# Emptying the second depthwise convolution's PSUM banks by ACT and DVE side by side, and taking DVE's running extremes by pairs of steps

## The chip, the core and the metric

The kernel runs on one core of one Trainium2 chip. The metric is the device time of one execution in microseconds (us). The engines are TensorE (PE), VectorE (DVE), ScalarE (ACT), GpSimd (POOL) and SyncE (SP, which issues most DMAs). Memory on the chip is SBUF (128 partitions) and PSUM (128 partitions, eight banks; PE writes its results there).

## What is computed

The input x is 8 images of 128 channels with 192 x 192 pixels, f32. Four convolutions follow each other: depthwise 3x3, pointwise 1x1, depthwise 3x3, pointwise 1x1. Each input and each weight is first quantised with one scale for the whole tensor, and that scale comes from the largest absolute value of the tensor:

```python
def fake_quant(x, bits):
    qmax = float(2 ** (bits - 1) - 1)
    scale = jnp.maximum(jnp.max(jnp.abs(x)) / qmax, 1e-08)
    q = jnp.clip(jnp.round(x / scale), -qmax - 1.0, qmax) * scale
    return x + jax.lax.stop_gradient(q - x)
y = qconv(x, w1, b1, groups=C, pad=1)      # 3x3, each channel by itself
y = qconv(y, p1, pb1, groups=1, pad=0)     # 1x1
y = jax.nn.relu(y)
y = qconv(y, w2, b2, groups=C, pad=1)      # 3x3: "the second conv" of this document
y = qconv(y, p2, pb2, groups=1, pad=0)
return jax.nn.relu(y) + x
```

So each convolution must be finished over all images, and its extremes known, before the next can start.

## The kernel before

There are five stages, one after the other, because of these whole-tensor scales. Stage 1 reads x for its largest value. Stage 2 is the first 3x3 convolution; its integer results go to the DRAM tensor `ints1`. Stage 3 does the first pointwise product for its extreme value alone. Stage 4 quantises `ints1` again, does the pointwise product, the ReLU and the second 3x3 convolution, stores int16 results in `ints2`, and keeps their running maximum and minimum. Stage 5 does the last pointwise product from `ints2`, adds x and writes the output.

The change is in stage 4. An image has 192 rows. A **step** is 8 rows (24 steps an image, 192 in all), a **chunk** is 4 steps (6 chunks an image). For step k:

- PE `pointwise` (L860): 4 matmuls into PSUM banks 0 to 3, from the quantised half chunk `half_f16`;
- ACT `relu4` (L762): one instruction from the four banks 0 to 3 into the image ring `rows2`;
- PE `depthwise` (L849, called by `conv4`): 144 small matmuls from the ring into banks 4 to 7;
- ACT `evac` (L690, called by `act_step4`): one instruction that empties the banks 4 to 7 into the int16 buffer `stage2[c % 3]` of the chunk (three such buffers);
- once per chunk, SP `store` (L266): 4 DMAs from `stage2` to `ints2`, and one load of a coming chunk of `ints1` (L287).

PE's order is `pointwise(k)`, then the convolution of step k-2, and so on. `conv4` waits until the banks 4 to 7 are emptied of the step before (L906), and until the ReLU of step k-1 is there. ACT's order is `relu4(k)`, then `evac(k-2)`. DVE's order for a chunk (`dve_chunk4`) is: `quant4` of the first half of the next chunk (L620), `highest` over the whole chunk before (L505, 6144 elements), `quant4` of the second half, `lowest` over the chunk before (L508). `highest` and `lowest` are elementwise: `acc2[0] = max(acc2[0], stage2)`, `acc2[1] = min(acc2[1], stage2)`. A `pointwise` of an even step waits for its `quant4` (L914). POOL copies two padding rows of the ring per chunk (L396, L403); the convolution of a chunk's last step waits for one of them (L905), that of its first step for the other.

After the last step, DVE takes the last chunk's `highest` and `lowest`, and `conv_max` (L532) folds `acc2` (L540, L544) and ends in the scale for stage 5 (up to L653). Stage 5's first instruction of DVE (L611) also needs `ints2` back from DRAM: SP waits for the stores (L331), then issues the loads (L333, by the helper L287).

Engine programs are in order: whatever stands behind a waiting instruction on its engine waits too. Within stage 4, the first image, the middle six (a hardware loop) and the last image are written separately for ACT and DVE; PE has its first and last steps outside its loop.

Of the kernel before, what the change touches and what calls it, by code (L numbers as in the profile page):

```python
# [15 lines left out]
NT = 4  # L16
# [9 lines left out]
def separable_convs(nc, x, dw_w, dw_q, dw_b, dw_bq, pw_w, pw_b, eyes, out):  # L26
# [25 lines left out]
    NS = NB * NSTEP  # L52
    WE = 1024
# [12 lines left out]
    with ExitStack() as ctx:  # L66
# [64 lines left out]
        acc2 = [view(ACC2_AT + k * YW, YW, I16) for k in range(2)]  # L131
        X5_AT = ACC2_AT + 2 * YW
# [74 lines left out]
        p4_evac = sem("p4_evac")  # L207
# [23 lines left out]
        def _(sp):  # L231
# [29 lines left out]
            def store(i, c, ints, stage, stored, evac, head_evac):  # L261
                sp.wait_ge(evac, NSTEP * i + (SPC * c + SPC + head_evac))
# [7 lines left out]
            def chunk2(i, c, last=False):  # L270
# [5 lines left out]
                store(i, c, ints1, stage1, p2_stored, p2_evac, HEAD2_EVAC)  # L276
# [33 lines left out]
            def chunk4(i, c, last=False):  # L310
# [4 lines left out]
                store(i, c, ints2, stage2, p4_stored, p4_evac, HEAD4_EVAC)  # L315
# [93 lines left out]
        def _(dve):  # L409
# [213 lines left out]
            def dve_chunk4(i, c, first=False, last=False):  # L623
                ahead = (i, c + 1) if c + 1 < NCH else (i + 1, 0) if not last else None
                before = (i, c - 1) if c else (i - 1, NCH - 1) if not first else None
                begin = first and c == 1
# [4 lines left out]
                if ahead:  # L631
                    quant4(*ahead, 1)
                if before:
                    lowest(before[1], stage2, acc2, p4_stats, begin)

            quant4(0, 0, 0)
            quant4(0, 0, 1)
            for c in range(NCH):
                dve_chunk4(0, c, first=True)
            with dve.Fori(1, NB - 1) as i:  # L640
                for c in range(NCH):
                    dve_chunk4(i, c)
            for c in range(NCH):
                dve_chunk4(NB - 1, c, last=True)
# [32 lines left out]
        def _(act):  # L677
# [88 lines left out]
            def act_step4(i, k, first=False):  # L766
# [3 lines left out]
                elif not first:  # L770
                    evac(i - 1, k - LAG4 + NSTEP, 4, stage2, p4_conv, p4_stored, p4_stats, p4_evac)
# [195 lines left out]
```

## Time and profile before

| | us |
|---|---|
| median of 3 runs | 2816.97 (2815.64 to 2817.55) |
| the profiled execution, its own time | 2826.07 |
| span of the profiled execution | 2824.3 |
| DVE busy in the span | 1845.6 (65%) |
| ACT busy | 1469.1 (52%) |
| PE busy | 1401.4 (50%) |
| DMA, GB/s over the span | 344 |

The span goes from the first to the last instruction of the profiled execution. "Busy" is the time in which an engine executes; waits are not in it. A releaser is what ended an idle time: "[0.57 <-ACT arena L690]" says that the engine sat idle for 0.57 us and that the ACT instruction of line 690 released it. Times in rows are in us from the span's start. Stage 4 reaches from about 1246 to 1945 us.

### The profile page before, as it was taken

The numbers are of one execution on the slowest core, as the hardware profiler recorded it, in microseconds if no ns is written. First come the engines' busy times: TensorE is split into PE (matmuls) and PEld (weight loads), VectorE is DVE, ScalarE is ACT, GpSimd is POOL, SyncE is SP. The second block draws the span as 40 slices with busy tenths as digits, with TensorE's granted clock in tenths as the row PEclk, the third lists the DMA queues.
The fourth block names the chain that finished last, engine by engine and source line by source line (L and its number), as shares of the span: only waits on it lengthen the run. The fifth ranks groups of instructions, "written<-read, shape, count | busy, mean of one in ns | idle before, by whom it ended". The sixth has DMA issues, their size and how long they took to land.

```text
span 2824.3 us, 106438 instructions
## 1 busy us (share of the span) xinstructions
PE 1401.4 (50%) x48482; PEld 829.2 (29%) x48482; DVE 1845.6 (65%) x1185; ACT 1469.1 (52%) x995; POOL 105.1 (4%) x175
## 2 busy tenths in 40 slices
PE   0000067777676577767777777774322322222322
PEld 0000045555454322225555555552100100011110
DVE  8999968777676799966666666665544444444444
ACT  0000056665555588868888888884433333333332
POOL 0000011111110000000000000000000000000000
PEclk9999999999899799989999999997566565555555
DMA  9999989999999777757888888887999999999999
GB/s 397 426 426 427 426 298 406 414 391 366 357 372 357 233 291 286 286 220 199 225 224 224 224 225 225 225 270 237 425 430 430 429 430 429 430 430 429 430 429 403
DMA packets 131503, 972.74 MB, mean 344 GB/s; under 512 B 15248, under 2 KB 15504, under 8 KB 64656
## 3 DMA queue, kind: packets, MB, share of 16 engines
q1 hardware_dynamic: 117648, 821.35, 78.9%
q10 hardware_dynamic: 13824, 151.00, 12.6%
q8 instruction: 16, 0.26, 0.0%
q14 instruction: 15, 0.12, 0.0%
HBM read 670.31 MB, written 301.99 MB: 344 GB/s over the span
## 4 chain that ended last, share of the span: by engine, by line
DMA 37%; PE 22%; SPq 15%; issue 9%; ACT 8%; DVE 7%; DVEq 0%; ACTq 0%; POOL 0%
DMA arena<-ints 23%; PE psum L849 13%; DMA arena<-x 11%; SPq L266 11%; ACT arena L690 5%; SPq L237 4%; DVE arena L659 3%; PE psum L860 3%; DMA out<-arena 2%; DVE col L478 2%; PE psum L836 2%; PE psum L894 2%; ACT arena L732 2%; DMA ints<-arena 2%; PE psum L889 1%
## 5 line engine op out<-in xcount | busy, mean ns | idle before, releaser
L690 ACT ACTIVATE arena<-psum 128x1536 int16<-128x1536 f32 x384 | 551.6, 1450 | 352.6 <-DMA ints<-arena 129.9
L860 PE MATMUL psum<-arena,pw_mat 128*128 128x384 f16 x1536 | 402.7, 403 | 643.5 <-DVE arena L611 553.3
L836 PE MATMUL psum<-arena,diag_pair 32*64 32x384 f16 x18432 | 434.8, 344 | 513.2 <-DVE arena L496 361.2
L792 ACT ACTIVATE arena<-psum,col 128x1536 f32<-128x1536 f32 x192 | 301.4, 1628 | 564.1 <-PE psum L860 475.9
L836 PEld LDWEIGHTS psum<-arena,diag_pair 32*64 32x64 f16 x18432 | 305.7, 111 | 642.2 <-issue 378.5
L849 PE MATMUL psum<-arena,diag 32*32 32x384 f16 x27648 | 366.8, 328 | 164.5 <-issue 93.4
L505 DVE TENSOR_TENSOR arena<-arena 128x6144 int16<-128x6144 int16 x96 | 322.3, 3357 | 189.0 <-ACT arena L690 189.0
L860 PEld LDWEIGHTS psum<-arena,pw_mat 128*128 128x128 f16 x1536 | 144.8, 113 | 864.6 <-issue 693.2
L849 PEld LDWEIGHTS psum<-arena,diag 32*32 32x32 f16 x27648 | 302.5, 88 | 256.0 <-issue 235.7
L611 DVE TENSOR_SCALAR arena<-arena,col 128x6144 int16<-128x6144 int16 x48 | 90.2, 1879 | 433.9 <-DMA arena<-ints 433.9
L478 DVE TENSOR_REDUCE col<-arena 128x1 f32<-128x3072 f32 x96 | 321.7, 3353 | 28.8 <-DMA arena<-x 28.4
L659 DVE TENSOR_TENSOR arena<-arena 128x3072 f32<-128x3072 f32 x96 | 317.9, 3351 | 14.7 <-ACT arena L792 14.7
L508 DVE TENSOR_TENSOR arena<-arena 128x6144 int16<-128x6144 int16 x96 | 322.9, 3364 | 0.0
L762 ACT ACTIVATE arena<-psum,col 128x1536 int16<-128x1536 f32 x192 | 312.7, 1629 | 10.3 <-PE psum L860 10.3
L704 ACT ACTIVATE arena<-arena,col 128x3072 int16<-128x3072 f32 x32 | 94.2, 2943 | 356.4 <-DVEq L486 356.4
L496 DVE TENSOR_SCALAR arena<-arena,col 128x3072 int16<-128x3072 f32 x64 | 116.8, 1826 | 147.8 <-PE psum L836 147.5
L620 DVE TENSOR_SCALAR arena<-arena,col 128x3072 int16<-128x3072 int16 x96 | 103.3, 1076 | 119.0 <-PE psum L860 119.0
L575 DVE CUSTOM_DVE_ANT_0 arena<-psum,arena 128x1024 f32<-128x1024 f32 x144 | 172.9, 1222 | 1.9 <-issue 1.8
L732 ACT ACTIVATE arena<-psum 128x1024 f32<-128x1024 f32 x144 | 141.8, 1020 | 31.8 <-DVE ymax L575 21.9
L889 PE MATMUL psum<-arena,pw_mat 128*128 128x512 f16 x288 | 110.6, 384 | 58.8 <-ACT arena L732 31.4
L890 PE MATMUL psum<-arena,pw_neg 128*128 128x512 f16 x288 | 110.1, 382 | 0.0
L726 ACT ACTIVATE arena<-arena,col 128x2048 int16<-128x2048 int16 x48 | 100.0, 2084 | 18.4 <-DVE col L470 18.4
(78 smaller groups left out, 398.2 us busy)
## 6 DMA issues: line engine op xcount, KB each, us to landing
arena<-x SPq DMA_DIRECT2D x282, 1536.0 KB, 22.3
arena<-ints SPq DMA_DIRECT2D x144, 1536.0 KB, 10.2
ints<-arena SPq DMA_DIRECT2D x384, 384.0 KB, 6.4
out<-arena ACTq DMA_DIRECT2D x96, 1536.0 KB, 14.2
pww<-pw_w SPq DMA_DIRECT2D x1, 128.0 KB, 2.1
eye_sb<-eyes SPq DMA_DIRECT2D x1, 80.0 KB, 2.0
dwwq<-dw_q SPq DMA_DIRECT2D x1, 36.0 KB, 1.9
dww<-dw_w SPq DMA_DIRECT2D x1, 9.0 KB, 1.7
```

What stands on the lines that cost most here:

```text
L266: sp.dma_start(dst, src).then_inc(stored[c % 3], 16)
L478: nc.vector.tensor_reduce(xmax[:, k:k + 1], xring[k], AX.X, ALU.max, apply_absolute_value=True).then_inc(p1_reduced, 1)
L505: nc.vector.tensor_tensor(acc[0], stage[c % 3] if first else acc[0], stage[c % 3], ALU.max)
L508: nc.vector.tensor_tensor(acc[1], stage[c % 3] if first else acc[1], stage[c % 3], ALU.min).then_inc(counted, 1)
L659: nc.vector.tensor_tensor(yout[q % 4], yout[q % 4], xring5[q % XS], ALU.add).then_inc(p5_sum, 1)
L690: nc.scalar.activation(dst, psum[:, bank:bank + NT, 0:TE], ACT.Copy, scale=BITS_ONE).then_inc(evacuated, 1)
L732: nc.scalar.activation(pw_diff[w % 2], psum[:, 2 * (w % 2):2 * (w % 2) + 2, :].rearrange("p k n -> p (k n)"), ACT.Relu).then_inc(p3_evac, 1)
L762: nc.scalar.activation(dst, src, ACT.Relu, bias=rbias2, scale=rscale2).then_inc(p4_relu, 1)
L792: nc.scalar.activation(dst, src, ACT.Relu, bias=obias, scale=oscale).then_inc(p5_relu, 1)
L836: last = nc.tensor.matmul(dst.rearrange("p (r w) -> p r w", w=W), diag_pair[i * QUAD:(i + 1) * QUAD, 3 * m + kw, :], four_apart(img1_f16, ...
L849: last = nc.tensor.matmul(dst.rearrange("p (r w) -> p r w", w=W), diag[i * QUAD:(i + 1) * QUAD, tap, :], four_apart(img2_f16, i, k * SR + ...
L860: last = nc.tensor.matmul(psum[:, bank + j, 0:TE], pw_mat[:, v, :], src, start=True, stop=True)
```

## The change

ACT's `evac` of stage 4 empties only the first two of the four banks (`ACT_BANKS = 2`). A new DVE instruction, `dve_evac4`, empties the other two, from PSUM into the same `stage2`. The semaphore `p4_evac` becomes two, `p4_evac_act` and `p4_evac_dve`; PE's `conv4` and SP's `store` wait for both. `highest` and `lowest` of the stage go by pairs of steps (half a chunk): `highest4` and `lowest4` work on 3072 elements, `acc2` has half its size, and `conv_max` starts its folding of it at half the length, so with one round less. DVE's order for a pair u becomes: evacuation of the even step of pair u-1, `lowest4` of pair u-2, `quant4` of pair u+1, evacuation of the odd step of pair u-1, `highest4` of pair u-1. Stage 2 is unchanged.

```diff
-        acc2 = [view(ACC2_AT + k * YW, YW, I16) for k in range(2)]
-        X5_AT = ACC2_AT + 2 * YW
+        acc2 = [view(ACC2_AT + k * HW, HW, I16) for k in range(2)]
+        X5_AT = ACC2_AT + 2 * HW
...
-            def store(i, c, ints, stage, stored, evac, head_evac):
-                sp.wait_ge(evac, NSTEP * i + (SPC * c + SPC + head_evac))
+            def store(i, c, ints, stage, stored, evacs, head_evac):
+                for evac in evacs:
+                    sp.wait_ge(evac, NSTEP * i + (SPC * c + SPC + head_evac))
...
-                dve.wait_ge(counted, NC)
-                n = RUN // 2
+                dve.wait_ge(counted, NC if k == 1 else 2 * NC)
+                n = acc[0].shape[1] // NT // 2
...
-            def quant4(i, c, h):
+            def quant4(i, u):
+
+                c, h = divmod(u, 2)
                 if h == 0:
                     dve.wait_ge(p4_in[c % 3], 16 * (NCH // 3) * i + 16 * (c // 3 + 1))
-                if not (isinstance(i, int) and i == 0 and c == 0):
-                    dve.wait_ge(p4_pw, NSTEP * i + (SPC * (c - 1) + 2 * h + 2))
+                if not (isinstance(i, int) and i == 0 and u < 2):
+                    dve.wait_ge(p4_pw, NSTEP * i + (2 * u - 2))
...
+            def dve_evac4(i, k):
+                c, t = divmod(k, SPC)
+                if t == 0 and not (isinstance(i, int) and i == 0 and c < 3):
+                    dve.wait_ge(p4_stored[c % 3], 64 * (NCH // 3) * i + 64 * (c // 3))
+                dve.wait_ge(p4_conv, NSTEP * i + (k + 1))
+                dst = stage2[c % 3].rearrange("p (g t n) -> p g t n", g=NT, t=SPC)[:, ACT_BANKS:NT, t, :]
+                nc.vector.tensor_scalar(dst, psum[:, 4 + ACT_BANKS:8, 0:TE], BITS_ONE, None,
+                                        ALU.mult).then_inc(p4_evac_dve, 1)
+
+            def pair_of_stage(u):
+                c, h = divmod(u, 2)
+                return stage2[c % 3].rearrange("p (g n) -> p g n", g=NT)[:, :, 2 * h * TE:(2 * h + 2) * TE]
+
+            def highest4(i, u, first=False):
+                dve.wait_ge(p4_evac_act, NSTEP * i + (2 * u + 2 + HEAD4_EVAC))
+                dve.wait_ge(p4_evac_dve, NSTEP * i + (2 * u + 2 + HEAD4_EVAC))
+                if not first:
+                    dve.wait_ge(p4_stats, NSTEP // 2 * i + u)
+                high = acc2[0].rearrange("p (g n) -> p g n", g=NT)
+                nc.vector.tensor_tensor(high, pair_of_stage(u) if first else high, pair_of_stage(u), ALU.max)
+
+            def lowest4(u, first=False):
+                low = acc2[1].rearrange("p (g n) -> p g n", g=NT)
+                nc.vector.tensor_tensor(low, pair_of_stage(u) if first else low, pair_of_stage(u),
+                                        ALU.min).then_inc(p4_stats, 1)
...
-            def dve_chunk4(i, c, first=False, last=False):
...
+            def dve_pair4(i, u, first=False, last=False):
+
+                before = (i, u - 1) if u else (i - 1, NPAIR - 1) if not first else None
+                two_before = (i, u - 2) if u > 1 else (i - 1, NPAIR + u - 2) if not first else None
+                ahead = (i, u + 1) if u + 1 < NPAIR else (i + 1, 0) if not last else None
+                if before:
+                    dve_evac4(before[0], 2 * before[1])
+                if two_before:
+                    lowest4(two_before[1], first and u == 2)
                 if ahead:
-                    quant4(*ahead, 0)
+                    quant4(*ahead)
                 if before:
-                    highest(*before, stage2, acc2, p4_stats, p4_evac, HEAD4_EVAC, begin)
...
+                    dve_evac4(before[0], 2 * before[1] + 1)
+                    highest4(*before, first and u == 1)
...
-                dst = stage[c % 3].rearrange("p (g t n) -> p g t n", g=NT, t=SPC)[:, :, t, :]
-                nc.scalar.activation(dst, psum[:, bank:bank + NT, 0:TE], ACT.Copy, scale=BITS_ONE).then_inc(evacuated, 1)
+                dst = stage[c % 3].rearrange("p (g t n) -> p g t n", g=NT, t=SPC)[:, 0:banks, t, :]
+                nc.scalar.activation(dst, psum[:, bank:bank + banks, 0:TE], ACT.Copy, scale=BITS_ONE).then_inc(evacuated, 1)
...
-                pe.wait_ge(p4_evac, PASS2 * n + (k + HEAD4_EVAC))
+                pe.wait_ge(p4_evac_act, PASS2 * n + (k + HEAD4_EVAC))
+                pe.wait_ge(p4_evac_dve, PASS2 * n + (k + HEAD4_EVAC))
```

## Rows read from the trace of the kernel before

**Rows 1.** Stretches of stage 4: length, busy time by engine, granted clock, DMA share, GB/s.

```profile
core 0: us, PE busy (x) PEld busy (x) DVE busy (x) ACT busy (x) POOL busy (x), PEclk, DMA share, GB/s
1400.00:1600.00 200.00, 151.20 (x8437) 107.10 (x8436) 122.81 (x57) 169.54 (x115) 8.57 (x28) 1.00 0.82 226
```

**Rows 2.** Timeline of steady steps, all engines: start, length, instruction [idle before <-releaser].

```profile
1600.95 3.36 DVE L505 TENSOR_TENSOR arena<-arena 128x6144 int16<-128x6144 int16 x1 [3.25 <-ACT arena L690]
...
1602.74 0.82 PE L860 MATMUL psum<-arena,pw_mat 128*128 128x384 f16 x4
1602.90 1.45 ACT L690 ACTIVATE arena<-psum 128x1536 int16<-128x1536 f32 x1 [0.55 <-PE psum L849]
1604.23 1.08 DVE L620 TENSOR_SCALAR arena<-arena,col 128x3072 int16<-128x3072 int16 x1
1604.25 1.63 ACT L762 ACTIVATE arena<-psum,col 128x1536 int16<-128x1536 f32 x1
...
1604.45 1.88 PE L849 MATMUL psum<-arena,diag 32*32 32x384 f16 x144 [0.89 <-issue]
1605.22 3.35 DVE L508 TENSOR_TENSOR arena<-arena 128x6144 int16<-128x6144 int16 x1
...
1606.37 1.45 ACT L690 ACTIVATE arena<-psum 128x1536 int16<-128x1536 f32 x1 [0.49 <-PE psum L849]
...
1607.96 1.88 PE L849 MATMUL psum<-arena,diag 32*32 32x384 f16 x144 [0.57 <-ACT arena L690]
...
1609.88 1.45 ACT L690 ACTIVATE arena<-psum 128x1536 int16<-128x1536 f32 x1 [0.54 <-PE psum L849]
```

**Rows 3.** ACT's timeline: the first and the last regular evacuation, and the final two.

```profile
1283.52 1.45 ACT L690 ACTIVATE arena<-psum 128x1536 int16<-128x1536 f32 x1 [3.41 <-PE psum L849]
...
1929.30 1.45 ACT L690 ACTIVATE arena<-psum 128x1536 int16<-128x1536 f32 x1 [0.49 <-PE psum L849]
1937.37 1.45 ACT L690 ACTIVATE arena<-psum 128x1536 int16<-128x1536 f32 x1 [6.62 <-PE psum L849]
1943.66 1.45 ACT L690 ACTIVATE arena<-psum 128x1536 int16<-128x1536 f32 x1 [4.83 <-PE psum L849]
```

**Rows 4.** ACT's groups by shape, whole run: busy, mean ns | idle before <-releasers.

```profile
L690 ACT ACTIVATE arena<-psum 128x1536 int16<-128x1536 f32 x384 | 551.6, 1450 | 352.6 <-DMA ints<-arena 129.9 <-PE psum L849 121.9 <-PE psum L836 100.7
...
L732 ACT ACTIVATE arena<-psum 128x1024 f32<-128x1024 f32 x144 | 141.8, 1020 | 31.8 <-DVE ymax L575 21.9 <-PE psum L890 9.9
```

**Rows 5.** DVE's groups by shape, whole run, columns as rows 4.

```profile
L508 DVE TENSOR_TENSOR arena<-arena 128x6144 int16<-128x6144 int16 x96 | 322.9, 3364 | 0.0
...
L659 DVE TENSOR_TENSOR arena<-arena 128x3072 f32<-128x3072 f32 x96 | 317.9, 3351 | 14.7 <-ACT arena L792 14.7
L575 DVE CUSTOM_DVE_ANT_0 arena<-psum,arena 128x1024 f32<-128x1024 f32 x144 | 172.9, 1222 | 1.9 <-issue 1.8
L496 DVE TENSOR_SCALAR arena<-arena,col 128x3072 int16<-128x3072 f32 x64 | 116.8, 1826 | 147.8 <-PE psum L836 147.5 <-DVE col L470 0.2
...
L540 DVE TENSOR_TENSOR arena<-arena 128x3072 int16<-128x3072 int16 x4 | 6.8, 1754 | 0.1
```

**Rows 6.** DVE's timeline in stage 3: an instruction behind one that reads PSUM.

```profile
1102.88 1.22 DVE L575 CUSTOM_DVE_ANT_0 arena<-psum,arena 128x1024 f32<-128x1024 f32 x1
...
1104.03 1.34 DVE L568 TENSOR_SCALAR arena<-arena,col 128x4096 int16<-128x4096 int16 x1
```

**Rows 7.** DVE's timeline at the end of stage 4.

```profile
1960.04 0.23 DVE L550 TENSOR_SCALAR col<-col 128x4 f32<-128x4 f32 x1
1960.30 0.17 DVE L551 TENSOR_TENSOR col<-col,dwbq 128x4 f32<-128x4 f32 x1
...
1962.81 0.26 DVE L653 TENSOR_SCALAR col<-col,pwb 128x1 f32<-128x1 f32 x1
```

**Rows 8.** Chain that ended last, from stage 4's end: start, length, what.

```profile
1943.66 1.46 ACT arena L690
...
1947.32 6.49 DMA ints<-arena
...
1953.89 9.79 DMA arena<-ints
1963.68 0.03 issue
1963.70 1.89 DVE arena L611
```

**Rows 9.** Stretches of one chunk's length in the last image, columns as rows 1.

```profile
1857.00:1871.00 14.00, 10.62 (x592) 7.52 (x592) 8.67 (x5) 11.88 (x10) 0.63 (x2) 1.00 0.82 224
1871.00:1885.00 14.00, 10.62 (x592) 7.52 (x592) 8.67 (x5) 11.86 (x9) 0.64 (x2) 1.00 0.97 306
```

More of the change, by code:

```diff
@@ L52, in separable_convs @@
     NS = NB * NSTEP
+    ACT_BANKS = 2
     WE = 1024
@@ L206, in separable_convs @@
         p4_conv = sem("p4_conv")
-        p4_evac = sem("p4_evac")
+        p4_evac_act = sem("p4_evac_act")
+        p4_evac_dve = sem("p4_evac_dve")
         p4_stats = sem("p4_stats")
@@ L275, in chunk2 @@
                         load2(i + 1, q - NQ)
-                store(i, c, ints1, stage1, p2_stored, p2_evac, HEAD2_EVAC)
+                store(i, c, ints1, stage1, p2_stored, [p2_evac], HEAD2_EVAC)
             for q in range(XS, AHEAD):
@@ L314, in chunk4 @@
                     load4(i + 1, c + 3 - NCH)
-                store(i, c, ints2, stage2, p4_stored, p4_evac, HEAD4_EVAC)
+                store(i, c, ints2, stage2, p4_stored, [p4_evac_act, p4_evac_dve], HEAD4_EVAC)
                 if last and c < XS - 1:
@@ L621, in quant4 @@
                                         ALU.mult, ALU.add).then_inc(p4_quant, 1)
-            def dve_chunk4(i, c, first=False, last=False):
-                ahead = (i, c + 1) if c + 1 < NCH else (i + 1, 0) if not last else None
-                before = (i, c - 1) if c else (i - 1, NCH - 1) if not first else None
-                begin = first and c == 1
+            def dve_evac4(i, k):
[6 more added lines that the diff above has]
+                                        ALU.mult).then_inc(p4_evac_dve, 1)
@@ L627, in dve_chunk4 @@
                 if ahead:
-                    quant4(*ahead, 0)
+                    quant4(*ahead)
                 if before:
-                    highest(*before, stage2, acc2, p4_stats, p4_evac, HEAD4_EVAC, begin)
[L631 to L639, printed above, removed]
@@ L640, in _ @@
-            with dve.Fori(1, NB - 1) as i:
[L641 to L644, printed above, removed]
-            highest(NB - 1, NCH - 1, stage2, acc2, p4_stats, p4_evac, HEAD4_EVAC)
-            lowest(NCH - 1, stage2, acc2, p4_stats)
+                    dve_evac4(before[0], 2 * before[1] + 1)
+                    highest4(*before, first and u == 1)
+            quant4(0, 0)
+            for u in range(NPAIR):
+                dve_pair4(0, u, first=True)
@@ L648, in _ @@
+            with dve.Fori(1, NB - 1) as i:
+                for u in range(NPAIR):
+                    dve_pair4(i, u)
+            for u in range(NPAIR):
+                dve_pair4(NB - 1, u, last=True)
+            dve_evac4(NB - 1, NSTEP - 2)
+            lowest4(NPAIR - 2)
+            dve_evac4(NB - 1, NSTEP - 1)
+            highest4(NB - 1, NPAIR - 1)
+            lowest4(NPAIR - 1)
             conv_max(3, CONV2, acc2, p4_stats, None)
@@ L680, in _, with evac @@
             nc.scalar.activation(pw_neg[:], psum[:, 0, 0:P], ACT.Copy, scale=-1.0).then_inc(pw_mats, 1)
-            def evac(i, k, bank, stage, conv, stored, counted, evacuated):
+            def evac(i, k, bank, banks, stage, conv, stored, counted, per_chunk, evacuated):
                 c, t = divmod(k, SPC)
@@ L749, in _ @@
             act.sem_inc(p4_relu, HEAD4_RELU)
-            act.sem_inc(p4_evac, HEAD4_EVAC)
+            act.sem_inc(p4_evac_act, HEAD4_EVAC)
             act.wait_ge(pool_filled, 2)
@@ L768, in act_step4 @@
                 if k >= LAG4:
-                    evac(i, k - LAG4, 4, stage2, p4_conv, p4_stored, p4_stats, p4_evac)
+                    evac(i, k - LAG4, 4, ACT_BANKS, stage2, p4_conv, p4_stored, p4_stats, 2, p4_evac_act)
                 elif not first:
-                    evac(i - 1, k - LAG4 + NSTEP, 4, stage2, p4_conv, p4_stored, p4_stats, p4_evac)
+                    evac(i - 1, k - LAG4 + NSTEP, 4, ACT_BANKS, stage2, p4_conv, p4_stored, p4_stats, 2, p4_evac_act)
             for k in range(NSTEP):
@@ L926, in _ @@
                 conv4(NB * NPASS2 - 1, k)
-            pe.wait_ge(p4_evac, NS + HEAD4_EVAC)
+            pe.wait_ge(p4_evac_act, NS + HEAD4_EVAC)
+            pe.wait_ge(p4_evac_dve, NS + HEAD4_EVAC)
             with pe.Fori(0, NB) as i:
```

8 lines of the change are left out of this document (5 added, 3 removed).

## The prediction

> **What bounds the kernel now.** I first read the stage 4 stretches for each engine's busy time: in 200 us, ACT is busy 169.5, PE 151.2, DVE 122.8, DMA 0.82 of the time, and PE's granted clock is 1.00 [rows 1]. No engine is full, so a cycle of waits must set the pace. The timeline shows it [rows 2]. A convolution starts at 1604.45; its evacuation starts on ACT at 1606.37, which is 1.92 us later; it takes 1.45; the next convolution starts at 1607.96, 0.14 after its end, and the next evacuation at 1609.88. All four banks that the convolution writes must be empty before it starts again, so PE and ACT take turns: 1.92 to 1.98 (start of a convolution to start of its evacuation) + 1.45 + 0.10 to 0.14. The reader is to see that `pointwise` (0.82, start 1602.74) and `relu4` (1.63, start 1604.25) lie wholly beside this cycle: the first beside the evacuation, the second beside the next convolution. From the first regular evacuation at 1283.52 (number 5, counting from 0) to number 189 at 1929.30 there are 184 intervals in 645.78 us, 3.51 us each [rows 3]. So I take 1.94 + 1.45 + 0.12 = 3.51 as the cycle. Before number 5 and after number 189 the intervals are 6 to 8 us long with PE itself standing in the middle of a convolution; the evacuation doesn't set them, and I count no gain there but the last evacuation's own.
>
> **The change, part by part.**
>
> *ACT's half.* 1536 elements take 1450 ns and 1024 take 1020 ns, thus 0.84 ns an element; for 768 I get 1020 - 256 x 0.84 = 0.81 us [rows 4]. If DVE did its half at once and in the same time, the cycle would be 1.94 + 0.81 + 0.12 = 2.87.
>
> *DVE's half: the term that no row shows.* No DVE row has one PSUM source and an int16 output. The nearest is L575, 1024 elements from PSUM (with a second source in SBUF) in 1222 ns; L659, 3072 f32 elements, takes 3351, so the slope is (3351 - 1222) / 2048 = 1.04 ns and 768 elements come to 1222 - 256 x 1.04 = 0.96 us [rows 5]. The upper end is L575 as it stands, 1.22. The lower end is L496, f32 from SBUF to int16, which runs at 0.52 ns an element (it takes 1826 where the two-source f32 L659 takes 3351): 1826 - 2304 x 0.52 = 0.63. I take 0.96, because L575 is the only row that reads PSUM.
>
> The Trainium skill, "VectorE: DVE Perf Modes", section "Why PSUM operands drop a tier", says that the fast two-port mode needs both SBUF ports, that PSUM has one DVE read port, and that an fp32 operand from PSUM is therefore held to one element per cycle. Its table of cycles (section on the trn2 errata) gives 120 + 768 cycles at 0.96 GHz, an estimate of 0.93 us. By that rule L496's speed is not to be had from PSUM, and the sum below would come out some 0.06 us shorter per pair of steps; no row before shows a one-source read of PSUM.
>
> *DVE's other work.* Per pair of steps DVE has two evacuations, one `lowest4`, one `quant4`, one `highest4`. The halved max and min have a row of the very shape and split access pattern, L540: 3072 elements in 1754 ns [rows 5]. `quant4` stays 1.08. When nothing has to be waited for, a DVE instruction starts before the modelled end of the one before: L505 at 1600.95 lasts 3.36, but L620 follows at 1604.23, 0.08 earlier than that; L508 follows L620 after 0.99 [rows 2]. Behind an instruction that reads PSUM it is the same: 1102.88 + 1.22 = 1104.10, the next starts at 1104.03 [rows 6]. These pairs have waits already satisfied between them, so such waits cost nothing visible. In a chain I count 0.88, 1.67 and 0.99 for an evacuation, a min or max, and a `quant4`.
>
> *The new cycle, a pair of steps.* DVE's order matters. Let the even step's convolution end and its evacuation on DVE start at 0. Then `lowest4` starts at 0.88, `quant4` at 2.55, and the odd step's evacuation can start at 3.54. Its convolution could start at 0.96 + 0.12 = 1.08 and be done by 1.08 + 1.94 = 3.02, so DVE is late by 0.52 and its queue decides here. The odd evacuation ends at 3.54 + 0.96 = 4.50, the next even convolution starts at 4.62 and its evacuation at 6.56. Between these, `highest4` waits for DVE's own evacuation, starts at about 4.53 (a dependent DVE pair has a gap of 0.03: 1960.04 + 0.23 to 1960.30 [rows 7]) and ends at 6.28, inside the time that PE needs: here PE decides. A pair takes 3.54 + 0.96 + 0.12 + 1.94 = 6.56 us where it took 7.02.
>
> What else could be late: the even `pointwise` waits for `quant4`, which ends at 3.63; with 0.09 to start and 0.76 to issue (0.82 less the usual overlap) the convolution behind it could start at 4.48, 0.14 before the evacuation lets it, so it is hidden. Its `relu4` runs about 4.6 to 6.2, before ACT is wanted for the evacuation at 6.56, and before POOL's copy for the convolution at 7.64. ACT's load falls to 0.81 + 1.63 per step. SP's `store` waits for one more semaphore, for a chunk that has three buffers; behind that wait stand the loads, which are issued three chunks ahead. DMA needs 0.82 x 14.04 = 11.5 us per chunk, and a chunk will take 13.12. `quant4` waits for a `pointwise` that is two steps old. All of these I cost at nothing.
>
> *The end of the stage.* The last `highest` and `lowest` shrink from 3.36 to 1.75 each and one round of folding (two instructions of 1.75) goes, some 6.7 us of DVE in all. But the first instruction of stage 5 was released by a DMA: last evacuation, stores (6.49), loads back (9.79), then L611 at 1963.70 [rows 8], while DVE's scale was ready at 1962.81 + 0.26 = 1963.07 [rows 7]. The DMA branch doesn't shorten, so I count none of the 6.7; only the last evacuation's 1.45 to 0.96, 0.5 us, is on the path. Stage 5 starts from there and moves with it as a whole.
>
> *Sum.* 92 pairs x (7.02 - 6.56) = 42.3, + 0.5 = 42.8 us. The profiled execution would go from 2826.07 to 2783.3; it lies 9.1 above the median, which I take as an offset of that execution, so the median goes from 2816.97 to 2774.2.
>
> **Rivals.**
>
> *A: DVE's starts don't overlap as I count.* Each of the three links behind the even evacuation then costs its duration plus 0.03 rather than less 0.08: 3 x 0.11 = 0.33 per pair, a pair of 6.89, a gain of 12 us: 2804. For it: the new waits are more and closer together, and a 0.96 us evacuation leaves the sequencer less time. Against: the overlap in [rows 2] and [rows 6]. The Trainium skill, "VectorE: DVE Perf Modes", section "The DRAIN you can't avoid", says that the next DVE instruction doesn't start until the pipe is empty; by that rule this rival would be the rule, and in the trace the next starts 0.08 before the row's end.
>
> *B: DVE reads PSUM at the rate of L496, 0.63 us.* The odd evacuation could start at 0.55 + 1.67 + 0.99 = 3.21; `quant4` ends at 3.30, and through `pointwise` the convolution starts at 4.15, so a pair takes 4.15 + 1.94 = 6.09. Gain 92 x 0.93 + 0.8 = 86: 2730. Only the f32 row from SBUF speaks for it.
>
> *C, the slower side: DVE's evacuation is dear.* It stands twice in the pair, which is 4.64 + 2 x its duration. It loses from a duration of 1.19 us on. At 1.22 the pair is 7.08 and the kernel 2822.5; at 1.45, what ACT needs for all four banks, 7.54, +48 us, 2865. For it: no row has this form, the output is strided, and ACT reads PSUM beside it all the time. Against: L575 reads PSUM with two sources beside ACT's L732 and keeps 1222 ns as its mean over 144.
>
> *D: no difference.* Either the evacuation comes out near 1.15, or DMA cannot be pressed together: a chunk of the last image with x loads for stage 5 has a DMA share of 0.97 already [rows 9], though the neighbour has 0.82. If stores and loads kept their pace the whole gain would go: 2817. Against: the other images have 0.82, and three buffers average over it.
>
> **How the numbers follow.** Forecast 0.60 (own range 2762 to 2791), A 0.18, B 0.06, C 0.08, D 0.08. The range 2755 to 2818 holds the forecast, A and most of D; B and C, whose ends (2730, 2822 to 2865) come from the bounds of the one unknown duration, are left out with 0.16 between them. About 0.2%, 5.6 us, is what a measurement can tell from no change: faster 0.84, same 0.08, slower 0.08.
>
> **What the profile will show.** DVE's evacuation group should have a mean near 956 ns (below 0.7: B; above 1.19: C), ACT's near 810, min and max 1754. Starts of the convolutions should alternate: about 3.0 us from an even one to the odd one and 3.5 from the odd one to the next even one, 3.28 on average; an even pattern of 3.4 or more says A. DVE should be busy about 95% in the steady stretch, with idle time only before the even evacuation, released by PE; ACT about 75%. L611 should still be released by the DMA, with DVE's scale ready some 7 us earlier. The prediction is wrong if the evacuation or a link of DVE's chain is off by more than 0.15 us, or if something other than DVE and PE ends the waits.

## The result, and the profile after

| | us |
|---|---|
| before, median of 4 runs | 2817.26 (2815.64 to 2825.13) |
| changed, median of 4 runs | 2782.07 (2777.87 to 2786.23) |
| ratio changed / before | 0.9869, 95% interval 0.9846 to 0.9892 |
| predicted | 2774.2, range 2755 to 2818 |
| changed, measured again later, 5 runs | 2776.22; ratio 0.9846, interval 0.9828 to 0.9864 |
| span of the changed kernel's profiled execution | 2776.1 |

The change gains 1.3%, at a second measurement 1.5%; 1.5% was predicted.

I read the changed kernel in the order of the rows of before. First DVE's, ACT's and PE's groups by shape over the steady part, 1284 to 1890 us (columns: busy, mean ns | idle before <-releasers):

```profile
L802 ACT ACTIVATE arena<-psum,col 128x1536 int16<-128x1536 f32 x181 | 295.5, 1633 | 67.4 <-PE psum L900 66.8 <-issue 0.3
...
L637 DVE TENSOR_SCALAR arena<-psum 128x768 int16<-128x768 f32 x182 | 173.6, 954 | 18.7 <-PE psum L889 16.2
L650 DVE TENSOR_TENSOR arena<-arena 128x3072 int16<-128x3072 int16 x91 | 160.0, 1759 | 15.6 <-DVE arena L637 13.9
L654 DVE TENSOR_TENSOR arena<-arena 128x3072 int16<-128x3072 int16 x91 | 159.1, 1748 | 0.0
L900 PE MATMUL psum<-arena,pw_mat 128*128 128x384 f16 x720 | 148.1, 328 | 65.1 <-DVE arena L628 65.1
L730 ACT ACTIVATE arena<-psum 128x768 int16<-128x768 f32 x181 | 146.8, 811 | 91.9 <-PE psum L889 91.9
L628 DVE TENSOR_SCALAR arena<-arena,col 128x3072 int16<-128x3072 int16 x90 | 96.7, 1075 | 0.0
```

L637 is DVE's evacuation: 954 ns where I had worked out 956. L730 is ACT's half: 811 ns for 0.81. L650 and L654, max and min, are 1759 and 1748 for 1754. Then the timeline of a chunk (convolution L889, `pointwise` L900, `relu4` L802, `quant4` L628), against [rows 2]:

```profile
1600.41 0.96 DVE L637 TENSOR_SCALAR arena<-psum 128x768 int16<-128x768 f32 x1 [0.30 <-PE psum L889]
...
1601.29 1.75 DVE L654 TENSOR_TENSOR arena<-arena 128x3072 int16<-128x3072 int16 x1
...
1602.95 1.07 DVE L628 TENSOR_SCALAR arena<-arena,col 128x3072 int16<-128x3072 int16 x1
1603.55 0.81 ACT L730 ACTIVATE arena<-psum 128x768 int16<-128x768 f32 x1 [0.74 <-PE psum L889]
1603.94 0.95 DVE L637 TENSOR_SCALAR arena<-psum 128x768 int16<-128x768 f32 x1
...
1604.15 0.82 PE L900 MATMUL psum<-arena,pw_mat 128*128 128x384 f16 x4 [0.64 <-DVE arena L628]
...
1604.99 1.88 PE L889 MATMUL psum<-arena,diag 32*32 32x384 f16 x144
...
1605.08 1.76 DVE L650 TENSOR_TENSOR arena<-arena 128x3072 int16<-128x3072 int16 x1 [0.19 <-DVE arena L637]
...
1606.91 0.96 DVE L637 TENSOR_SCALAR arena<-psum 128x768 int16<-128x768 f32 x1
...
1610.44 0.95 DVE L637 TENSOR_SCALAR arena<-psum 128x768 int16<-128x768 f32 x1
...
1611.65 1.88 PE L889 MATMUL psum<-arena,diag 32*32 32x384 f16 x144 [0.17 <-issue]
...
1613.64 0.96 DVE L637 TENSOR_SCALAR arena<-psum 128x768 int16<-128x768 f32 x1 [0.30 <-PE psum L889]
```

DVE's evacuations start 3.53 us apart from an even step to the odd one (1600.41 to 1603.94, 1606.91 to 1610.44), with no idle time of DVE between: that was 3.54 in the prediction. From the odd to the next even one it is 2.97 (1603.94 to 1606.91) or 3.20 (1610.44 to 1613.64), in turn (in seven of its 46 places the 3.20 is 3.12 or 3.13), where I had 3.02 for all. Over the steady part, number 5 to number 189 again (compare [rows 3]):

```profile
1272.95 0.96 DVE L637 TENSOR_SCALAR arena<-psum 128x768 int16<-128x768 f32 x1 [2.78 <-PE psum L889]
...
1881.24 0.96 DVE L637 TENSOR_SCALAR arena<-psum 128x768 int16<-128x768 f32 x1 [0.52 <-PE psum L889]
...
1895.64 0.96 DVE L637 TENSOR_SCALAR arena<-psum 128x768 int16<-128x768 f32 x1 [2.94 <-PE psum L889]
```

184 intervals in 608.29 us are 3.306 each, where before it was 3.510 and I expected 3.28. Last, busy time over 200 us, against [rows 1]:

```profile
1400.00:1600.00 200.00, 161.88 (x9025) 114.27 (x9024) 188.82 (x151) 147.23 (x121) 10.02 (x29) 1.00 0.85 237
```

DVE 94% (95 expected), ACT 74% (75), granted clock 1.00 as before. The end of the stage, first the chain that ended last, then DVE's timeline, against [rows 8] and [rows 7]:

```profile
1895.64 0.97 DVE arena L637
...
1898.86 6.50 DMA ints<-arena
...
1905.43 9.61 DMA arena<-ints
```

```profile
1907.68 0.27 DVE L693 TENSOR_SCALAR col<-col,pwb 128x1 f32<-128x1 f32 x1
1915.07 1.88 DVE L615 TENSOR_SCALAR arena<-arena,col 128x6144 int16<-128x6144 int16 x1 [7.12 <-DMA arena<-ints]
```

DVE's scale is ready at 1907.95, and L615, stage 5's first instruction (L611 before), starts at 1915.07 because only then a DMA lands. DVE now waits 7.12 us there: its shorter tail brought nothing.

Where the gain lies, from the first evacuation to stage 5's first instruction: before 1257.40 to 1963.70, 706.3 us; after 1248.28 to 1915.07, 666.8. That is 39.5 us: 645.78 - 608.29 = 37.5 in the steady part, 1.5 ahead of it, 0.6 behind the last evacuation's start, and nothing between number 189 and the last. The two profiled spans differ by 48.2, though: 9.1 us more lie ahead of the first evacuation, where both kernels issue the same work, and stage 5 took 0.4 us longer. The executions scatter ahead of stage 4: with the changed kernel profiled again the first evacuation starts at 1241.45, in another run of this study, with the same work ahead of it, at 1260.41. So the times of two kernels can be compared to some us only, and I read small effects from the intervals of stage 4.

### The profile page after: what moved, and what is told of

Read it like the earlier page. It is cut to its first block, busy times and chain, and to the rows that moved or that the text cites. A ratio compares the mean times of both kernels' runs of the same rounds, so it can differ in the third digit from the quotient of the medians.

```text
span 2776.1 us, 107136 instructions
## 1 busy us (share of the span) xinstructions
PE 1410.8 (51%) x48482; PEld 833.3 (30%) x48482; DVE 2024.1 (73%) x1471; ACT 1362.5 (49%) x995; POOL 105.0 (4%) x175
## 4 chain that ended last, share of the span: by engine, by line
DMA 40%; PE 18%; DVE 17%; SPq 12%; issue 8%; ACT 3%; DVEq 0%; ACTq 0%; POOL 0%
DMA arena<-ints 24%; DMA arena<-x 11%; SPq L270 9%; PE psum L889 7%; DVE arena L654 6%; DMA ints<-arena 4%; DVE arena L628 3%; DVE arena L699 3%; PE psum L900 3%; SPq L240 3%; PE psum L876 3%; DMA out<-arena 2%; DVE col L482 2%; PE psum L934 2%; ACT arena L772 2%
## 5 line engine op out<-in xcount | busy, mean ns | idle before, releaser
L900 PE MATMUL psum<-arena,pw_mat 128*128 128x384 f16 x1536 | 404.6, 405 | 698.0 <-DVE arena L615 552.9
L730 ACT ACTIVATE arena<-psum 128x1536 int16<-128x1536 f32 (+1 forms) x384 | 428.4, 1130 | 339.9 <-PE psum L889 119.2
L900 PEld LDWEIGHTS psum<-arena,pw_mat 128*128 128x128 f16 x1536 | 145.3, 113 | 923.7 <-issue 747.7
L615 DVE TENSOR_SCALAR arena<-arena,col 128x6144 int16<-128x6144 int16 x48 | 90.2, 1879 | 440.2 <-DMA arena<-ints 440.2
L889 PE MATMUL psum<-arena,diag 32*32 32x384 f16 x27648 | 367.8, 329 | 66.0 <-DVE arena L637 45.5
L802 ACT ACTIVATE arena<-psum,col 128x1536 int16<-128x1536 f32 x192 | 313.5, 1633 | 80.1 <-PE psum L900 79.5
L889 PEld LDWEIGHTS psum<-arena,diag 32*32 32x32 f16 x27648 | 302.7, 88 | 157.7 <-issue 137.2
L637 DVE TENSOR_SCALAR arena<-psum 128x768 int16<-128x768 f32 x192 | 183.2, 954 | 48.4 <-PE psum L889 45.9
L650 DVE TENSOR_TENSOR arena<-arena 128x3072 int16<-128x3072 int16 x96 | 168.8, 1759 | 16.1 <-DVE arena L637 13.9
L509 DVE TENSOR_TENSOR arena<-arena 128x6144 int16<-128x6144 int16 x48 | 160.9, 3353 | 23.9 <-ACT arena L730 23.9
L654 DVE TENSOR_TENSOR arena<-arena 128x3072 int16<-128x3072 int16 x96 | 167.9, 1749 | 0.0
L512 DVE TENSOR_TENSOR arena<-arena 128x6144 int16<-128x6144 int16 x48 | 162.0, 3375 | 0.0
```

The source lines that it names most:

```text
L637: nc.vector.tensor_scalar(dst, psum[:, 4 + ACT_BANKS:8, 0:TE], BITS_ONE, None, ALU.mult).then_inc(p4_evac_dve, 1)
L654: nc.vector.tensor_tensor(low, pair_of_stage(u) if first else low, pair_of_stage(u), ALU.min).then_inc(p4_stats, 1)
L730: nc.scalar.activation(dst, psum[:, bank:bank + banks, 0:TE], ACT.Copy, scale=BITS_ONE).then_inc(evacuated, 1)
L802: nc.scalar.activation(dst, src, ACT.Relu, bias=rbias2, scale=rscale2).then_inc(p4_relu, 1)
L889: last = nc.tensor.matmul(dst.rearrange("p (r w) -> p r w", w=W), diag[i * QUAD:(i + 1) * QUAD, tap, :], four_apart(img2_f16, i, k * SR + ...
L900: last = nc.tensor.matmul(psum[:, bank + j, 0:TE], pw_mat[:, v, :], src, start=True, stop=True)
```

## The experiments

Theory 1 is that of the prediction: within a pair of steps DVE's queue sets one interval (from the even step's evacuation to the odd one's), and PE with the evacuation sets the other. Its rivals say that DVE's total work decides, or the length of the evacuation alone. An interval is always the time from the start of one evacuation to the start of the next, and a mean interval goes over the 184 from number 5 to number 189. The runs were made in three groups, each with runs of the kernel before on the same chip (their medians: 2821.23, 2822.36 and 2817.30); a ratio is that to the kernel before of the same group.

**Each half of the change alone.** `pairs_alone` gives ACT its four banks back:

```diff
-    ACT_BANKS = 2
+    ACT_BANKS = NT
...
-                if before:
-                    dve_evac4(before[0], 2 * before[1])
...
-                    dve_evac4(before[0], 2 * before[1] + 1)
```

> ACT empties all four banks again; DVE's max and min stay by pairs of steps. Theory 1 (before, PE and ACT take turns: 1.94 + 1.45 + 0.12): nothing in that cycle changes, evacuations follow each other every 3.51 us, time 2817 within 3. Rival (the finer max and min themselves bring something, since DVE's work is spread more evenly): intervals below 3.51 and a time below 2811.

Measured: 2815.48, ratio 0.9983 (0.9966 to 0.9999), mean interval 3.510 as before. The finer extremes alone do nothing to the pace of stage 4.

`split_alone` keeps the split and the order, but takes max and min over chunks:

```diff
-                if two_before:
-                    lowest4(two_before[1], first and u == 2)
+                if u % 2 and not (first and u < 3):
+                    lowest((u // 2 - 1) % NCH, stage2, acc2, p4_stats, first and u == 3)
...
-                    highest4(*before, first and u == 1)
+                if u % 2 == 0 and before:
+                    highest4(before[0], before[1] // 2, first and u == 2)
```

> ACT and DVE empty two banks each, in the changed order, but max and min go over whole chunks of four steps (3.36 us each), so that they stand once per chunk in DVE's queue between two evacuations. Theory 1 (what stands in DVE's queue between two evacuations decides the interval): the four intervals of a chunk are 0.88 + 3.28 + 0.99 = 5.15, then 3.0, 3.0, and 0.99 + 3.28 = 4.3, in sum 15.5 us where the kernel before has 14.04: slower by 47 x 1.45 = 68 us, about 2885. Rival (a shorter evacuation is worth its own difference, the rest of DVE's work lies beside): 4 x 3.02 = 12.1 us per chunk, about 2725.

Measured: 2934.37, ratio 1.0407 (1.0375 to 1.0438): slower by 113 us where I expected 68. The split loses without the finer extremes; the rival (2725) is out. But the price was too low. The intervals of most chunks are 5.12, 4.4, 2.98 and 4.43; the second was to be 3.0. PE's timeline, then stretches of the same place (columns as [rows 1]), and last PE's timeline in another chunk:

```profile
1601.83 1.89 PE L879 MATMUL psum<-arena,diag 32*32 32x384 f16 x144 [1.78 <-ACT arena L792]
1605.96 1.02 PE L890 MATMUL psum<-arena,pw_mat 128*128 128x384 f16 x4 [2.24 <-DVE arena L628]
1606.91 3.09 PE L879 MATMUL psum<-arena,diag 32*32 32x384 f16 x144
```

```profile
1601.80:1603.80 2.00, 1.89 (x144) 1.57 (x144) 2.00 (x1) 0.04 (x2) 0.00 (x0) 1.00 0.95 247
...
1605.90:1606.20 0.30, 0.24 (x2) 0.18 (x3) 0.30 (x1) 0.00 (x0) 0.00 (x0) 1.00 0.76 205
...
1607.00:1608.40 1.40, 1.40 (x80) 0.95 (x82) 0.00 (x0) 1.38 (x1) 0.00 (x0) 0.50 0.98 377
...
1611.00:1613.00 2.00, 1.81 (x144) 1.57 (x144) 1.07 (x2) 1.46 (x1) 0.00 (x0) 1.00 0.01 6
```

```profile
1355.60 0.82 PE L890 MATMUL psum<-arena,pw_mat 128*128 128x384 f16 x4 [2.24 <-DVE arena L628]
1356.43 1.89 PE L879 MATMUL psum<-arena,diag 32*32 32x384 f16 x144
```

`quant4` stands behind the 3.35 us min, and PE idles for 2.24 us, after an idle time of 1.78 us ahead of the convolution before. Its granted clock is still 1.00 (2.4 GHz) when `pointwise` starts and falls to 0.50 (1.2 GHz) within it; the convolution that follows takes 3.09 us where it takes 1.88 at 1.00. In 41 of the 46 chunks of the steady part the second interval is 3.83 to 4.45. In the other five the same pause of 2.24 us stands there, but the convolution takes 1.89 (1356.43) and the interval is 2.97. Over the 46 chunks the second intervals are 53 us longer than 3.0 each. The mean interval is 4.164, so the steady part is 184 x (4.164 - 3.510) = 120 us longer, 52 more than expected: as much as the slow convolutions cost.

**The same work taken from either half.** Both runs leave `highest4` out (it runs once), so DVE has 168 us less to do; `lowest4` takes over its waits. In `min_only_early` the min stays ahead of `quant4`; in `min_only_late` it stands behind the odd evacuation:

```diff
-                    lowest4(two_before[1], first and u == 2)
+                    lowest4(two_before[1], first and u == 2, two_before[0])
...
-                    highest4(*before, first and u == 1)
+                    if first and u == 1:
+                        highest4(*before, True)
```

```diff
-                if two_before:
-                    lowest4(two_before[1], first and u == 2)
...
-                    highest4(*before, first and u == 1)
+                    if first and u == 1:
+                        highest4(*before, True)
+                    lowest4(before[1], first and u == 1, before[0])
```

> The changed kernel without highest4 (taken once, to fill its buffer; the maximum isn't kept, so the scale of stage 5 is not the reference's). What is left, lowest4, stays in its place, between the even evacuation and quant4. 96 instructions of 1.76 us are gone, 168 us of DVE's time, from the half where PE is said to decide. Theory 1: nothing or almost nothing, intervals 3.53 and 2.97 to 3.20 as in the changed kernel, 2775 to 2786. Rival (DVE's total work decides): a large gain, up to 92 x 0.5 = 46 us.

> As min_only_early (the maximum isn't kept here either), but lowest4 stands in highest4's place, behind the odd evacuation, so that the same work is gone from the other half. Theory 1: the interval from even to odd loses 1.67 of DVE's 3.54 and falls to what PE and the evacuation need, about 3.0 to 3.2; the other stays 2.97 to 3.20, but its DVE queue (evacuation, 0.19 wait for itself, 1.68) just fits. A pair takes 6.0 to 6.3 us where it took 6.61: gain 92 x 0.3 to 0.55 = 28 to 50 us, 2732 to 2754. Rival (total work): the same time as min_only_early.

Measured: early 2776.02, ratio 0.9828 (0.9804 to 0.9852), mean interval 3.294, so still the changed kernel's 3.306 but for 0.012, although DVE was busy only 136 us in 200. (The 0.012 are in the long interval from odd to even, now mostly 3.12.) Late 2737.92, ratio 0.9701 (0.9677 to 0.9725), intervals 3.14, 2.98, 2.98 and 3.21, mean 3.077. Equal work removed, next to nothing in one place and 38 us in the other. DVE's timeline of the early one:

```profile
1499.55 0.96 DVE L637 TENSOR_SCALAR arena<-psum 128x768 int16<-128x768 f32 x1 [2.02 <-PE psum L894]
1500.43 1.75 DVE L659 TENSOR_TENSOR arena<-arena 128x3072 int16<-128x3072 int16 x1
1502.09 1.08 DVE L628 TENSOR_SCALAR arena<-arena,col 128x3072 int16<-128x3072 int16 x1
1503.08 0.95 DVE L637 TENSOR_SCALAR arena<-psum 128x768 int16<-128x768 f32 x1
```

DVE idles 2.02 us ahead of the even evacuation, and the even half still takes 3.53. The rival of total work is out.

**The price of the evacuation.** Only `ACT_BANKS` changes, to 1 and to 3.

> ACT empties one bank, DVE three. DVE's evacuation becomes 0.96 + 384 x 0.00104 = 1.36 us. Theory 1: the duration stands twice in the pair: 1.28 + 1.67 + 0.99 = 3.94, and 1.36 + 2.0 to 2.2 = 3.4 to 3.6, so a pair takes 7.3 to 7.5: slower than before (7.02) by 92 x 0.4 = 37 us, about 2855. Rival (only the longer of the two evacuations counts, 2 x (1.36 + 2.06) = 6.84): about 2800.

> ACT empties three banks (estimate 1020 + 128 x 0.84 = 1.13 us), DVE one (0.56). Theory 1: DVE's queue in the even half is 0.48 + 1.67 + 0.99 = 3.14, PE with ACT's evacuation needs 1.13 + 2.0 to 2.1 = 3.15 to 3.25 in both halves; a pair takes 6.3 to 6.5: gain against the changed kernel 92 x 0.1 to 0.3 = 10 to 28 us, 2752 to 2770. Rival (2 and 2 is the balance because each half of the banks is then emptied fastest): slower than the changed kernel, 2 x (1.13 + 2.06) with DVE's 0.4 still behind, 6.8, about 2800.

Measured: one bank 2853.76, ratio 1.0099 (1.0075 to 1.0123), intervals 3.93 and 3.37 to 3.60, mean 3.702 (pair 7.40); DVE's 1152 elements take 1353 ns. Three banks 2760.54, ratio 0.9766 (0.9740 to 0.9793), intervals 3.14 to 3.22, mean 3.190; DVE's 384 elements 557 ns, ACT's 1152 take 1130 ns. Both are inside what theory 1 gives. The first is the slower side, case C of the prediction: with an evacuation of 1.35 us on DVE the split loses to the kernel before. The second says that two and two is not the best division, since in the changed kernel DVE's queue is the longer one.

**The term that was off.** `one_semaphore` lets both engines raise one semaphore; PE, and likewise SP's `store` and DVE's `highest4`, wait for that one:

```diff
-                pe.wait_ge(p4_evac_act, PASS2 * n + (k + HEAD4_EVAC))
-                pe.wait_ge(p4_evac_dve, PASS2 * n + (k + HEAD4_EVAC))
+                pe.wait_ge(p4_evac, 2 * PASS2 * n + 2 * (k + HEAD4_EVAC))
```

> The changed kernel, but both engines raise one semaphore and PE's convolution waits for it once rather than for two. In the changed kernel the convolutions of a pass's first two steps start 0.26 us after DVE's evacuation has ended, the other two 0.10 us; the first two are those that carry three waits on one instruction. Theory (the waits handled after the late one cost the 0.16): all four start after 0.10, the long free interval 3.20 becomes 2.97 to 3.05, gain 46 x 0.15 to 0.23 = 7 to 11 us against the changed kernel, about 2768 to 2775. Rival (it is DVE's write or the loop of PE that costs it): intervals stay 3.53, 2.97, 3.53, 3.20 and so does the time, 2778 to 2786.

Measured: 2773.00, ratio 0.9829 (0.9800 to 0.9858), mean interval 3.279, the intervals 3.53, 3.02, 3.53, 3.01. DVE's timeline, an odd and an even evacuation:

```profile
1505.99 0.95 DVE L635 TENSOR_SCALAR arena<-psum 128x768 int16<-128x768 f32 x1
1507.07 1.76 DVE L647 TENSOR_TENSOR arena<-arena 128x3072 int16<-128x3072 int16 x1
1509.01 0.96 DVE L635 TENSOR_SCALAR arena<-psum 128x768 int16<-128x768 f32 x1 [0.19 <-PE psum L886]
```

The 3.20 is gone; the 2.97 rose to 3.02, so the net is 184 x 0.027 = 5 us and not 7 to 11. The time alone couldn't have shown it.

By the rows of the changed kernel the 3.20 had two parts more than the 2.97. The convolution starts 0.26 us after the end of DVE's evacuation (1611.39 to 1611.65) where elsewhere it is 0.10 (1604.89 to 1604.99), and the evacuation starts 1.99 us after the convolution's start (1611.65 to 1613.64) where elsewhere it is 1.92 (1604.99 to 1606.91). With the one semaphore the first is 0.15 at all four convolutions of a chunk, and the second 1.92 in the six middle images.

The number of waits, which the expectation had named, is not what sets these places apart. In the compiled program no instruction carries more than two waits, and a longer list is spread over several instructions ahead of the work. At the two convolutions with 0.26 us the wait for DVE's evacuation isn't on the last of these instructions: one more, with ACT's wait and another, stands between it and the matmuls. At the two with 0.10 us it is on the last one, beside ACT's. In `one_semaphore` the joined wait is alone on the last one, at all four: 0.15. The kernel before fits too: its wait for the evacuation is on the last instruction, with a second wait beside it where the convolution starts 0.10 us after the evacuation, alone where it is 0.15. DVE's evacuation of a chunk's first step is the same case: in the six middle images its wait for the convolution isn't on the last instruction in five chunks of six, which have 1.99, and is on the last one in the sixth, which has 1.92. So the cost goes with the place of the wait that is fulfilled last. That is a comparison of compiled programs; no run moved a wait and nothing else.

**DVE's tail.** `longer_tail` adds 10.7 us to it:

```diff
             lowest4(NPAIR - 1)
+            for _ in range(6):
+                dve.wait_ge(p4_stats, 2 * NC)
+                low = acc2[1].rearrange("p (g n) -> p g n", g=NT)
+                link(nc.vector.tensor_tensor(low, low, pair_of_stage(NPAIR - 1), ALU.min))
```

> The changed kernel with the last lowest4 repeated 6 times, each waiting for the one before (a minimum taken again changes nothing): 6 x (1.75 + 0.03) = 10.7 us more of DVE between the last evacuation and stage 5. In the changed kernel L615, stage 5's first DVE instruction, stands idle for 7.12 us until a DMA lands, 19.4 us after the last evacuation's start. Theory 1 (the DMA branch hides DVE's tail): L615 moves by 10.7 - 7.1 = 3.6 us only, to about 23.0 us, released by DVE's own scale. Rival (DVE's tail is on the path, so its 6.7 us were part of the gain): 19.4 + 10.7 = 30.1.

Measured: 2781.75, ratio 0.9877 (0.9850 to 0.9904). The last evacuation starts at 1894.95, L615 at 1917.94, 22.99 us later, where 23.0 was expected and 30.1 by the rival. No idle time stands ahead of L615 any more:

```profile
1917.76 0.27 DVE L697 TENSOR_SCALAR col<-col,pwb 128x1 f32<-128x1 f32 x1
1917.94 3.66 DVE L615 TENSOR_SCALAR arena<-arena,col 128x6144 int16<-128x6144 int16 x2
```

The first 7.1 us of added work are free; the some 7 us that the change saved there brought nothing.

**Balancing the two halves.** `quant_by_steps` cuts `quant4` in two, one part per half (PE and SP wait for the single steps accordingly):

```diff
-                    quant4(*ahead)
+                    quant4(ahead[0], 2 * ahead[1])
                 if before:
                     dve_evac4(before[0], 2 * before[1] + 1)
+                if ahead:
+                    quant4(ahead[0], 2 * ahead[1] + 1)
+                if before:
                     highest4(*before, first and u == 1)
```

> The changed kernel with quant4 cut into single steps (1536 elements, estimate 1077 - 1536 x 0.26 = 0.68 us each), one behind the even evacuation and its min, one behind the odd evacuation ahead of its max. Theory 1 (DVE's queue between two evacuations decides where it is longer than what PE needs): both intervals are 0.88 + 1.67 + 0.60 = 3.15, or PE's 3.20 where that is longer; a chunk takes 12.7 us where the changed kernel takes 13.2: gain 47 x 0.5 = 24 us, about 2755 to 2760. Rival (DVE's total work decides): DVE's work per pair rises by 0.2 us, so slower by up to 18 us, 2796 to 2800.

Measured: 2746.40, ratio 0.9741 (0.9710 to 0.9772), intervals 3.13, 3.13, 3.13 and 3.20, mean 3.144: DVE has more work than in the changed kernel (busy 200.00 us in 200, where it was 188.82), and the kernel is faster by some 30 us. The rival of total work is out a second time. Against the expectation the gain is some us larger: 184 x (3.306 - 3.144) = 30 us where 24 were expected.

Two runs joined this with the single semaphore, or put the balance into the banks instead: `ACT_BANKS = (3, 2)` for even and odd steps, with one semaphore and `quant4` by pairs.

> quant4 by single steps and the one semaphore together. Theory 1: DVE's queue of 3.13 decides in all four intervals, and the 3.19 seen once per chunk in quant_by_steps, which is PE's late start, goes: mean 3.13, gain 46 x 0.06 = 3 us against quant_by_steps, about 2743. Rival: no difference, 3.144.

> One semaphore, quant4 by pairs as in the changed kernel, ACT empties three banks of an even step and two of an odd one. Theory 1: DVE's queue in the even half is 0.48 + 1.67 + 0.99 = 3.14 beside PE with ACT's 1.13, which needs 3.20 (seen in act_three_banks); the odd half takes 3.02 (seen in one_semaphore): mean 3.11, 184 x (3.306 - 3.11) = 36 us below the changed kernel, about 2742 to 2746. Rival (DVE's quant4 to pointwise path becomes the longest, 3.22 + 0.12 + 0.82 + 0.06 = 4.22, against 3.20 + 0.96 + 0.12 = 4.28): no loss, within 0.06 of it.

Measured: 2747.41, ratio 0.9733 (0.9712 to 0.9755), mean 3.126, all intervals but two 3.12 to 3.13; and 2746.21, ratio 0.9733 (0.9714 to 0.9752), mean 3.128, intervals 3.18 to 3.26 and 3.02 to 3.10. The first has no idle time of DVE left:

```profile
1400.00:1600.00 200.00, 171.36 (x9516) 120.52 (x9494) 200.00 (x193) 155.32 (x129) 14.02 (x32) 1.00 0.89 252
```

The 3 us that the first was to gain on `quant_by_steps` are in the intervals (184 x 0.018) and not in the time. The second missed its 3.11 by 0.018: the interval with ACT's three banks came out at up to 3.26 for 3.20. These two versions and `quant_by_steps` beat both kernels and can't be told apart by their times.

The changed kernel itself, beside them:

> The changed kernel itself beside the other runs of this call: 2778 to 2786, mean interval 3.31 in stage 4.

Measured: 2776.22, ratio 0.9846 (0.9828 to 0.9864), mean interval 3.309. The median lies 2 us below the range that I gave from the first runs, with the interval in its place. A difference of that size is within the scatter ahead of stage 4: the profiled execution of this run is the one with its first evacuation at 1241.45.

## Why the prediction was right, point by point

- **The bound.** PE and ACT took turns before. `pairs_alone` keeps ACT's four banks and keeps 3.510.
- **The unknown term.** DVE's evacuation from L575's slope, 0.96 us, measured 0.954. Rivals B (0.63) and C (1.19 and more) fell with it. The widths 384, 768 and 1152 take 557, 954 and 1353 ns: 1.04 ns an element. The Trainium skill, "VectorE: DVE Perf Modes", section "Why PSUM operands drop a tier", which holds an fp32 PSUM operand to one element per cycle, is borne out by this slope; the estimate of 0.93 us from that page's table of cycles is 0.03 short of the row.
- **DVE's queue.** 0.88 + 1.67 + 0.99 = 3.54, measured 3.53, with 3072-element max and min at the row of L540. Rival A fell: starts overlap the modelled end of the instruction before by 0.07 to 0.09. The Trainium skill, "VectorE: DVE Perf Modes", section "The DRAIN you can't avoid", lets the next instruction start when the pipe is empty, but adds that one which is not held starts earlier. By the first sentence alone the interval would have been rival A's 3.87; the rows of DVE's chain here show the second.
- **The half where PE decides.** Predicted 3.02, measured 2.97 and 3.12 to 3.20: this term was mis-sized. I had taken 0.12 us from the end of an evacuation to the next convolution, and 1.94 from there to its evacuation, as means over the kernel before, and gave no price to PE's second wait; from DVE's rows I had concluded that satisfied waits "cost nothing visible". Measured are 0.10 + 1.92 in one place and 0.26 + 1.99 in the other. PE's start is 0.16 us later at two of four convolutions, one of which lies on the path. A pair takes 6.61 for 6.56. That is 184 x (3.306 - 3.28) = 4.8 us, which takes the 42.8 to 38.
- **The first steps.** The other 1.5 us that make 39.5 lie ahead of number 5, where I had counted no gain because the intervals were said to be 6 to 8 us long. That reading was wrong for two of the five: before they are 5.88, 6.31, 4.07, 3.48 and 6.38, after 5.49, 5.93, 3.53, 3.33 and 6.39.
- **The time itself.** The median fell by 35.2 us, at the second measurement by 41.1, for 42.8 predicted. This scatter is larger than the 4.8 and the 1.5 us above, so the times alone don't tell the predicted gain from the 39.5; the intervals do. The two errors also have opposite signs. And the 9.1 us that I took as an offset of the profiled execution didn't carry over: the changed kernel's profiled execution lies 4.2 us below its median.
- **The chances.** B and C, left out of the range, have 0.06 + 0.08 = 0.14 between them, not 0.16.
- **A second term,** hidden here: DVE's wait for its own evacuation. I took 0.03 from the chain of tiny instructions; L650 starts 0.19 after the end of L637. `highest4` thus ends at 1606.84 and the even evacuation starts at 1606.91: the slack that I had put at 0.28 is 0.07. In `one_semaphore` the same wait is 0.13.
- **The end of the stage.** From the last evacuation's start to DVE's scale it was 19.41 us before and is 12.31 now, and the 7.1 less were not on the path: L615 was released by the DMA with 7.12 us to spare, and `longer_tail` shows where DVE's tail begins to count.
- **Covers costed at nothing.** `pointwise` behind `quant4` was, in fact, on the edge: the convolution follows it at once (1604.15 + 0.82 = 1604.97, start 1604.99), and the evacuation lets it go at 1604.89 + 0.10. Both ends are equal; I had said 0.14 of room. DMA (busy share 0.85 for 0.82 before) and POOL ended no wait of PE, ACT or DVE between 1284 and 1890 us, the last image included, so rival D fell too.

## What to carry to other kernels

Where an in-order engine gets a second job inside a cycle of others, price each interval by what stands in that engine's queue between two occurrences of the job, not by its total load: here 168 us of work removed gave nothing in one place and 38 us in the other, and one instruction split in two, more work in sum, was worth 30 us. The shorter hand-over paid here only with the helper's own long instructions cut at the same time; alone the cut gave at most 0.3%, and the hand-over alone lost 4%. When two semaphores guard one hand-over, read in the rows how long after the later one the work starts: here it was 0.10, 0.15 or 0.26 us. Before a shorter tail is counted, look at what released the first instruction of the next stage.

## What the runs showed of the hardware that I had not expected

- **PE's clock after short pauses.** In `split_alone` PE idles 1.7 to 1.8 us, works 1.89, and idles 2.24. Read within the next convolution, the granted clock is then 0.50 (1.2 GHz) in 40 of 45 chunks, and this convolution takes up to 3.11 us for 1.88; by the one after, the clock is back at 1.00. In the other five, with the same pauses, it stays 1.00 and the convolution takes 1.88 to 1.89. Where the clock fell, the stall was paid twice.
- **POOL behind a DVE `quant4`.** POOL sets two padding rows per image to zero. The MEMSET of the lower one (L405, now L409; 192 elements) took 258 to 259 ns before, with DVE idle beside it, each of 8. In the changed kernel it takes 804 to 808, each of 8. Its timeline, then the other MEMSET's, then the lower one's in `quant_by_steps`:

```profile
1397.99 1.07 DVE L628 TENSOR_SCALAR arena<-arena,col 128x3072 int16<-128x3072 int16 x1
1398.42 0.81 ACT L730 ACTIVATE arena<-psum 128x768 int16<-128x768 f32 x1 [0.59 <-PE psum L889]
1398.45 0.81 POOL L409 MEMSET arena<- 128x192 int16 x1 [2.50 <-PE psum L889]
...
1402.13 0.26 POOL L402 MEMSET arena<- 128x192 int16 x1 [2.87 <-PE psum L889]
1402.17 0.96 DVE L637 TENSOR_SCALAR arena<-psum 128x768 int16<-128x768 f32 x1 [0.30 <-PE psum L889]
```

```profile
1312.95 0.67 DVE L629 TENSOR_SCALAR arena<-arena,col 128x1536 int16<-128x1536 int16 x1
1313.42 0.40 POOL L409 MEMSET arena<- 128x192 int16 x1 [2.42 <-PE psum L894]
```

It begins at 1398.45, within DVE's `quant4`, and ends 0.2 us after it (1397.99 + 1.07 = 1399.06). In `quant_by_steps`, with a `quant4` of 0.67 us, it takes 0.40 and again ends 0.2 us after it. Beside DVE's evacuation from PSUM (1402.17) a MEMSET keeps its 0.26. The Trainium skill, "SBUF — State Buffer", section "Who interferes with whom", says that DVE in a two-port mode and GpSimd lock each other out of a shared pair of ports for a whole instruction; the rows agree. Nobody waited for this MEMSET here.
- **The place of a wait.** PE's convolution starts 0.26 us after the end of DVE's evacuation where another instruction with waits stands behind the one that waited for it, 0.10 where it is the last with a second wait beside it, and 0.15 where it is the last and alone. DVE's start behind PE's convolution shows 1.99 and 1.92 in the same way.
